# A transformer block with routed experts: five expert blocks computed while the last batch closes, in one program

## The diff under test

Both programs become one, without a barrier; the second one's tiles are laid over tiles of the first that are free by then. When three batches are routed, a first table is made from their counts: only full blocks (128 tokens of one expert), of which there are at least five. These five are loaded, gathered and computed on all engines in between the instructions that close the last batch. The first two use split products, blocks 2 to 4 native fp32 products on unsplit weights. A second table, from all the counts less the blocks already used, gives the other 18 blocks. For this the third batch is closed earlier beside the last one's attention steps, with its modulation on VectorE rather than GpSimd.

```diff
+    EARLY = -(-((B - 1) * S - E * (P - 1)) // P)
+    LATER = TILES - EARLY
+    SPLIT_EARLY = 2
...
+            HT, G, U, AT, Y = O[0], ST[0], ST[1], O[1], X[2]
...
-            CLOSE_T = [None] + [14] * (B - 2) + [12]
+            CLOSE_T = [None] + [14] * (B - 2) + [8]
+            CLOSE_NORM = [None] + [7] * (B - 2) + [5]
+            WO1 = [None] + [4] * (B - 2) + [3]
+            TABLE_AT = 12
...
-            ROUTE[B - 1].append((B - 2, 13))
+            ROUTE[B - 1].append((B - 2, 9))
...
 SyncE
+                sp.wait_ge(early_table, 1)
+                sp.wait_ge(slots_written, 16 * TPB * (B - 1))
+                for i in range(EARLY):
+                    load_idx(i)
                 store_x1(B - 1)
                 store_h2(B - 1)
+
+                sp.wait_ge(table, 1)
+                sp.wait_ge(slots_written, 16 * TPB * B)
+                for i in range(EARLY, TILES):
+                    load_idx(i)
...
 GpSimd
+                close_gate(B - 1)
                 close_slots(B - 2)
+                pool.wait_ge(gb_stored, 16)
+                pool.wait_ge(h2_stored, 16 * (B - 1))
+                gather(0)
+                gather(1)
+                pool.wait_ge(x1_stored, 16 * (B - 1))
+                wait(pool, close_pool, "wo_g", B - 1)
+                gather_residual(0)
+                pool.wait_ge(o_by_row, HEADS * B)
+                gather_residual(1)
+                gather(2)
                 close_rstd(B - 1)
+                gather(3)
+                gather(4)
+                scatter(0)
+                gather_residual(2)
                 close_slots(B - 1)
+                scatter(1)
+                gather_residual(3)
+                pool.wait_ge(zeros_stored, 32)
+                pool.wait_ge(h2_stored, 16 * B)
+                gather(EARLY)
...
 ScalarE
                 beside(B - 1, STEPS - 1)
+                early_split((0, "up"))
+                A(sg[0:1, 0:1], ident[0:1, 0:1], ACT.Silu)
+                early_split((1, "gate"))
                 evacuate_o(B - 1, 1)
+                early_split((1, "up"))
+                rows_hi(0, 0)
+                silu(0)
+                rows_hi(1, 1)
                 close_norm(B - 1)
+                evacuate_a(0)
+                silu(1)
                 close_t(B - 1)
+                rows_full(2)
                 close_lg(B - 1)
...
 VectorE
+                early_split((0, "gate"))
+                early_split((0, "up"))
                 norm(B - 1, HEADS - 1)
+                early_split((1, "gate"))
                 c = B - 1
+                close_x1(c, 0)
+                rows_lo(0, 0)
+                close_x1(c, 1)
                 close_stats(c)
+                rows_lo(1, 1)
+                product(0)
                 close_nmr(c)
+                early_split((1, "up"))
+                close_half_h2(c, 0)
+                close_half_h2(c, 1)
+                product(1)
+                wait(dve, row_pool, "xh", B - 1)
+                output(0, 0, 0)
                 close_route(c)
                 close_slot(c)
+                other_counts()
+                other_tiles()
+                output(0, 1, 1)
+                product(2)
+                output(1, 0, 2)
+                dve.wait_ge(table, 1)
+                early_split((5, "gate"))
...
 TensorE
                 transpose_rows(0, 0, 0)
+                close_wo(c, 1, 1)
                 gate(0, 0)
                 transpose_rows(0, 1, 1)
                 up(0, 0)
+                gate(1, 1)
+                transpose_a(0)
+                up(1, 1)
+                close_t(c)
+                transpose_rows(1, 0, 2)
+                down(0, e_pe[0])
+                close_logits(c)
+                transpose_a(1)
+                close_lgt(c)
+                full_gate(2)
+                close_prefix(c)
+                count(c)
+                transpose_rows(1, 1, 3)
+                down(1, e_pe[1])
+                full_up(2)
+                full_gate(3)
+                transpose_a(2)
+                transpose_rows(2, 0, 4)
+                down(2, e_pe[2])
+                full_up(3)
+                full_gate(4)
+                transpose_a(3)
+                down(3, e_pe[3])
+                pe.wait_ge(table, 1)
+                transpose_rows(2, 1, 5)
+                full_up(4)
+                transpose_a(4)
+                down(4, e_pe[4])
+                gate(1, 5)
+                transpose_rows(3, 0, 6)
+                up(1, 5)
...
+                def full_product(bank, i, weights):
+
+                    for k in range(KD):
+                        last = T.matmul(bank[:, :], full(i)[:, k, :], weights[:, ds(e_pe[i], 1), k, :].rearrange("p e n -> p (e n)"),
+                                        start=(k == 0), stop=(k == KD - 1))
+                    return last
```

More of the change, by code:

```diff
@@ new lines, in build @@
+            RING = 6
+            idx = [sa_(f"idx{j}", [P, 1], i32) for j in range(RING)]
+            flat_k = lambda two: two[:, :, :].rearrange("p k n -> p (k n)")
+            over_i = lambda two: two.rearrange("p (k i) -> p k i", k=KD)
+            heads_of = lambda four, j: over_i(flat_k(four)[:, j * KD * I:(j + 1) * KD * I])
+            wg_hi = [heads_of(qa[0], 0), over_i(flat_k(ka[0]))]
+            wg_lo = [heads_of(qa[0], 1), over_i(flat_k(kb[0]))]
+            wu_hi = [heads_of(qb[0], 0), over_i(flat_k(t_hi))]
@@ new lines, in build @@
+            wu_lo = [heads_of(qb[0], 1), over_i(flat_k(t_lo))]
+            quarter = lambda two, j: flat_k(two)[:, j * D:(j + 1) * D]
+            ht_hi, ht_lo = ([quarter(w_hi, 2 * i_ + j).rearrange("p (k c) -> p k c", k=KD) for j in range(2)] for i_ in range(2))
+            hg = [va[0][:, :, :, :].rearrange("p t g c -> p (t g c)")[:, j * D:(j + 1) * D] for j in range(2)]
+            sg, prod = prob[:, 0, :], prob[:, 1, :]
+            a_t = o_row[:, :, :]
+            yb = [mod_a[:, j, :] for j in range(2)]
@@ L206, in build @@
             counted = sem("counted")
+            early_table, table = sem("early_table"), sem("table")
+            idx_loaded = [sem(f"idx_loaded{j}") for j in range(RING)]
+            gathered = [sem(f"gathered{j}") for j in range(2)]
+            scattered = [sem(f"scattered{j}") for j in range(2)]
+            tr_done, up_done, at_done, down_done = sem("tr_done"), sem("up_done"), sem("at_done"), sem("down_done")
+            gate_done = sem("gate_done")
+            ht_ready, silu_done, a_ready, at_ready, y_ready = (sem("ht_ready"), sem("silu_done"), sem("a_ready"),
+                                                               sem("at_ready"), sem("y_ready"))
+            res_gathered = [sem(f"res_gathered{j}") for j in range(2)]
+            gated = sem("gated")
+            gate_hi_done, gate_split, up_hi_done, up_split, ht_hi_done = (sem("gate_hi_done"), sem("gate_split"), sem("up_hi_done"),
+                                                                          sem("up_split"), sem("ht_hi_done"))
             row_dve = Stage("row_dve", names("st", TPB) + names("ag", TPB) + ["var", "nmr", "nrme", "rinv"])
@@ L277, in wait, with free_at, split_no, steps @@
                     w(eng, stage.sem, stage.after(step, n))
+            assert TILES % 2 == 1 and EARLY % 2 == 1
+            def free_at(i):
+                return i - EARLY + SPLIT_EARLY - 1 if isinstance(i, int) and EARLY <= i < EARLY + 2 else i - 1
+            def split_no(i):
+                return i if isinstance(i, int) and i < EARLY else i - (EARLY - SPLIT_EARLY)
+            def steps(eng, body):
+                body(EARLY + 1, 0, EARLY // 2, (EARLY // 2 + 1, 1, EARLY + 2))
+                with eng.Fori(EARLY // 2 + 1, TILES // 2 - 1) as q:
+                    body(2 * q + 1, 1, q, (q + 1, 0, 2 * q + 2))
+                    body(2 * q + 2, 0, q, (q + 1, 1, 2 * q + 3))
+                q = TILES // 2 - 1
+                body(2 * q + 1, 1, q, (q + 1, 0, 2 * q + 2))
+                body(2 * q + 2, 0, q, None)
+            def expert(engine, i):
+                return nc.values_load(tile_expert[0:1, ds(i, 1)], engines=[engine], min_val=0, max_val=E - 1)
+            def weights_of(tensor, e):
+                return tensor[:, ds(e, 1), :, :].rearrange("p e k i -> p (e k i)")
+            def flat(two):
+                return two.rearrange("p k i -> p (k i)")
             block = att.enter_context(nc.Block())
@@ L501, in _ @@
+                gather(4)
+                scatter(0)
+                gather_residual(2)
                 close_slots(B - 1)
+                scatter(1)
[3 more added lines that the diff above has]
+                gather(EARLY)
+                pool.wait_ge(x1_stored, 16 * B)
+                for i in range(EARLY + 1, TILES + 4):
+                    if i < TILES:
+                        gather(i)
+                    scatter(i - 4)
+                    if i - 2 < TILES:
+                        gather_residual(i - 2)
@@ L517, in _, with silu, evacuate_a, gate_hi @@
```

(112 more changed lines are left out.)

401 lines of the change are left out of this document (164 added, 237 removed).

## The computation

```python
mod = (silu(c) @ wmod).reshape(4, 6, 1, -1)
sa, ca, ga, sb, cb, gb = ...          # ga, gb kept at least 0.25 from zero
h = layernorm(x) * (1 + ca) + sa
x = x + ga * attention(h)             # rms norm, 4 heads of 64, 2 key/value groups, softmax, Wo, residual h
h = layernorm(x) * (1 + cb) + sb
expert = argmax(h @ router_w)         # one of 8 for each token
y = (silu(h @ gate_w[expert]) * (h @ up_w[expert])) @ down_w[expert]   # 256 -> 512 -> 256
out = x + gb * y
```

## Where the time went without the edit

| | before |
|---|---|
| median of 3 runs | 397.07 us (395.82 to 402.27) |
| profiled execution: time, span of the trace | 396.68 us, 395.0 us |
| TensorE busy | 309.7 us (78%) |
| VectorE busy | 229.9 us (58%) |
| ScalarE busy | 200.2 us (51%) |
| GpSimd busy | 170.0 us (43%) |
| mean granted TensorE clock | 0.918 |

### One profiled run, no edit

How to read it: one execution, slowest core, us unless ns; L and a number is a source line. 1 busy time by engine, 2 the same in 40 slices (tenths; PEclk the granted TensorE clock), 3 DMA queues, 4 the chain that set the end, 5 groups by cost and what they waited for, 6 DMA issues and landing times. The chain is left out here.

```text
span 395.0 us, 5391 instructions
## 1 busy us (share of the span) xinstructions
PE 309.7 (78%) x1433; PEld 218.2 (55%) x1434; DVE 229.9 (58%) x484; ACT 200.2 (51%) x368; POOL 170.0 (43%) x142
## 2 busy tenths in 40 slices
PE   3376686598997989989899724029999999999991
PEld 1155353374564646655464412018888888888870
DVE  4644663468356665648341444345777777877850
ACT  2635454555676756464336221055666666666630
POOL 5104145015503860504135230344777777777641
PEclk9958799789999999999999985558999999999998
DMA  7435626960095038203103421013233333333220
GB/s 231 169 97 126 220 97 216 391 263 0 0 291 176 2 102 259 50 5 87 61 14 41 148 53 53 0 28 95 86 84 90 102 106 90 96 105 104 84 68 0
DMA packets 32873, 42.33 MB, mean 107 GB/s; under 512 B 6953, under 2 KB 24493, under 8 KB 32852
## 3 DMA queue, kind: packets, MB, share of 16 engines
q1 hardware_dynamic: 26676, 30.13, 24.7%
q0 software_dynamic: 4560, 11.16, 9.5%
q10 hardware_dynamic: 1616, 0.80, 0.7%
HBM read 33.19 MB, written 11.90 MB: 114 GB/s over the span
## 5 line engine op out<-in xcount | busy, mean ns | idle before, releaser
L1100 PE MATMUL bank<-prob,va 128*65 128x512 f32 x128 | 67.9, 613 | 5.7 <-ACT prob L648 5.6
L1087 PE MATMUL bank<-qa,ka 128*128 128x512 f32 x64 | 51.6, 806 | 2.6 <-DVE qb L745 2.6
L751 DVE TENSOR_REDUCE neg_max<-bank 128x1 f32<-128x512 f32 x64 | 41.5, 685 | 16.7 <-PE bank L994 16.4
L648 ACT ACTIVATE prob<-bank 128x512 f32<-128x512 f32 x64 | 37.9, 593 | 22.5 <-PE bank L1088 22.3
L1308 PE MATMUL fbank<-w_down,a_t 128*128 x184 | 43.5, 379 | 0.8 <-ACT a_t L1342 0.8
L1252 POOL DMA_INDIRECT out_dram<-yb,idx x23 | 31.7, 1378 | 26.1 <-DVE yb L1409 20.1
L1386 DVE TENSOR_TENSOR wg_lo<-w_gate,wg_hi 128x1024 fp32r<-128x1024 f32 x23 | 28.2, 1225 | 24.0 <-issue 14.5
L1237 POOL DMA_INDIRECT hg<-h_d,idx x23 | 31.1, 1350 | 19.0 <-DMA idx<-slots_d 9.1
L1308 PEld LDWEIGHTS fbank<-w_down,a_t 128*128 128x128 f32 x184 | 34.8, 189 | 6.4 <-issue 1.0
L549 ACT ACTIVATE qa<-bank 64x512 fp32r<-64x512 f32 x32 | 19.0, 592 | 33.1 <-PE bank L920 32.5
L1337 ACT ACTIVATE sg<-fbank 128x512 f32<-128x512 f32 x23 | 13.8, 598 | 41.0 <-PE fbank L1283 41.0
(11 more groups left out here) (195 smaller groups left out, 702.5 us busy)
## 6 DMA issues: line engine op xcount, KB each, us to landing
w_gate<-L_ffn_gate_w_dram SPq DMA_DIRECT2D x8, 512.0 KB, 8.1
w_up<-L_ffn_up_w_dram SPq DMA_DIRECT2D x8, 512.0 KB, 8.6
w_down<-L_ffn_down_w_dram SPq DMA_DIRECT2D x8, 512.0 KB, 8.2
xh_d<-w_down SPq DMA_DIRECT2D x4, 512.0 KB, 7.1
x<-xh_d SPq DMA_DIRECT2D x4, 512.0 KB, 5.4
res_d<-mod_d SPq DMA_DIRECT2D x1, 2048.0 KB
res_d<-x SPq DMA_DIRECT2D x4, 512.0 KB, 6.0
h_d<-crow SPq DMA_DIRECT2D x4, 512.0 KB, 3.3
```

Of the source, the lines that this page charges most:

```text
L648: A(prob[:, s % 2, :], ST[s % 2][:, :], ACT.Exp, scale=SCALE).then_inc(exped, 1)
L751: V.tensor_reduce(neg_max[:, i:i + 1], X[2 + i % 2][:, :], AX.X, ALU.max, negate=True).then_inc(prep_dve.sem, 1)
L1087: T.matmul(ST[s % 2][:, :], ka[b % 2][:, hh // HPG, c], qa[b % 2][:, hh, :], start=True, stop=False)
L1100: T.matmul(O[hh % 2][0:DH + 1, :], va[b % 2][:, t, hh // HPG, :], prob[:, s % 2, :], start=(t == 0), stop=(t == TPB - 1)).then_inc(pved, 1)
```

## Expected

The last stretch was taken as TensorE-bound, the one ahead as chain-bound. Five blocks (27.8 us), closing products (4) and stalls (6) from 230.3 us gave 268 us; saving 4 x 5.14 + 2.1 = 22.7 us gave 374 us, range 365 to 384.

## Timing with the edit

The kernel now needs 2.8% less time.

The kernel took 387.51 us (median of 4 runs, 385.32 to 390.06); the kernel before, 399.67 us (median of 4, 395.82 to 403.73). The ratio is 0.9716, with a 95% interval of 0.9652 to 0.9779: faster by 2.8%, about 11 us, half of the 22.7 us that were forecast, and outside the range of 365 to 384 us. The profiled execution took 390.06 us, with a span of 388.3 us; it is the slowest of the four.

What follows compares the result with a forecast made beforehand.

Steps and rivals of the forecast that it cites:

- the loop's price and its count: Loop over expert blocks: each block repeats every 5.14 us, and 18 blocks instead of 22 remain, saving 4 x 5.14 us.
- the step that put this gate product at 268 us: Hand-over to the loop: block 5's first gate product at 230.3 + 37.8 = 268 us, against 270.1 us for its earlier counterpart.
- 31.8 us of TensorE's work: Gap before the loop: five early blocks at 27.8 us plus an estimated 4 us of closing products.
- 6 us of stalls: Gap before the loop: 6 us estimated because VectorE, ScalarE and GpSimd interleave splits, products and gathers with the closing chain.
- The start of the early blocks: After attention: early blocks fill TensorE's gap from the end of the last output projection, 230.3 us.
- The closing chain: Last batch's layer norm, routing and block table: interleaving with early work was covered by the estimated 6 us of stalls.
- The barrier: Between block table and index loads: dropping it removes 7.5 us, part of which the slot scatters need anyway.
- Native products: Three of the five early blocks: native products replace split ones, and each such block needs 0.7 us more.

## Looking back

### Why the prediction was wrong

The direction was right, and so were the loop's price and its count: the loop repeats every 5.17 us (5.14 us before), and 18 blocks follow the first gate product of block 5 where 22 followed that of block 1 before. The four blocks fewer are 4 x 5.14 = 20.6 us. What failed is the step that put this gate product at 268 us, from 230.3 us for the start of the early blocks, 31.8 us of TensorE's work, priced by rows of the loop, and 6 us of stalls. It began at 282.56 us in the trace, 12.5 us later than its counterpart at 270.1 us before, and that took back more than half of the 20.6 us: the spans of the two profiled executions differ by 395.0 - 388.3 = 6.7 us, the medians of all runs by about 12 us (ratio 0.9716, 0.9652 to 0.9779).

The main cause that an edit showed is the order of TensorE's instructions at the hand-over from the five early blocks to the loop. The change puts the wait for the second table and the transpose of block 5's rows ahead of the rest of block 4. TensorE stood still for 3.70 us, and then did block 4's rest at a granted clock of 0.58, its down product in 3.75 us. With only these instructions exchanged, so that block 4's rest came first, the standstill was gone, the same product took 1.97 us, and block 5's gate product began 51.1 us after the transpose of the last attention head, against 57.2 and 55.5 us in two profiled executions of the change: 4.4 to 6.0 us of the 14.6 us miss. The same exchange in a kernel whose early gathers take constant token numbers brought that product from 54.4 to 48.8 us after the last head. The device times don't resolve it: the ratio to the kernel before is 0.9698 (0.9564 to 0.9832) with the exchange and 0.969 (0.9462 to 0.9919) for the change run again. So the price comes from the traces, one execution each.

The miss can be laid out term by term in the change's own trace, from the transpose of the last attention head (the last head) at 225.41 us. The last column is the kernel with block 4's rest first and constant token numbers for the early gathers:

| term | forecast | change | block 4 first, rows known |
|---|---|---|---|
| last head to block 0's rows | 4.9 us | 10.7 us | 8.6 us |
| TensorE busy from there to block 5's gate product | 31.8 us | 38.1 us | 34.6 us |
| TensorE idle in that stretch | 6 us | 8.4 us | 5.6 us |
| sum | 42.7 us | 57.2 us | 48.8 us |

The busy time is that of these windows (columns: window, length, TensorE, weight loads, VectorE, ScalarE, GpSimd, granted clock, DMA), first of the change:

```profile
236.00:282.50 46.50, 38.10 (x152) 24.75 (x153) 22.67 (x62) 13.90 (x26) 20.64 (x21) 0.87 0.35 88
```

And of the kernel in which only block 4's rest was moved first:

```profile
235.80:276.80 41.00, 35.49 (x152) 23.35 (x152) 21.44 (x61) 13.23 (x26) 17.62 (x19) 0.94 0.34 87
```

The same 152 products take 38.10 us at a mean granted clock of 0.87 and 35.49 us at 0.94: part of the "work" term is the clock, which was 0.58 over the 8.7 us behind the standstill. TensorE's idle time is 5.5 us in that kernel, so the forecast's 6 us of stalls came true once the order was mended.

- **The start of the early blocks.** The forecast let them begin when the last output projection was done, at 230.3 us. Block 0's rows came at 236.06 us: the last slot scatter of the third batch is issued at 224.13 us and lands 5.25 us later, the index load takes 1.99 us, the gather 2.77 us. With constant token numbers for these gathers, and so without that wait (the early blocks then compute other rows), block 0's rows were transposed 8.6 us after the last head in place of 10.0 to 10.7 us, and block 5's gate product came 1.1 to 2.8 us earlier; with block 4 first as well, 2.3 us earlier than with that alone. So this looks like a separate loss of about 2 us, near the 1.7 us by which two traces of the change differ.
- **The closing chain.** It was forecast as delayed by some of 6 us of stalls. The last quarter of the last output projection is issued behind the transpose of block 0's rows, and everything after it slid: closing transposes 247.57 us (238.33 before), table 258.6 us (250.7 before). A full reordering that put the closing work first brought the closing transposes to 18.2 us after the last head (20.5 to 22.2 us in the change), but block 5's gate product stayed at 56.0 us, and other holes opened (2.09, 1.63 and 2.67 us on TensorE); with block 4's rest first as well it came at 55.2 us. What the slide alone costs stays open.
- **The barrier.** The forecast named 7.5 us between the table and the index loads, a part of which the slot scatters need anyway; its sum does not use them. From the issue of the last slot scatter to the first index load it was 258.24 - 250.41 = 7.8 us with the barrier and 267.95 - 259.52 = 8.4 us without it: no gain shows in the change. With the closing work first it was 264.86 - 258.22 = 6.6 us, also without the barrier, so the time moves with what else is issued around the scatters. This is read from the traces; no run took the barrier away alone.
- **Native products.** The forecast of 0.7 us more for each such block fits: a pair of native products starts 1.72 us after the one before it, the six split products 1.39 us.

In the best of the runs (block 4 first, rows known) the gate product of block 5 is still 48.8 us after the last head, 6.2 us more than forecast: a start 3.7 us later and 2.8 us more busy time, less 0.4 us of idle time. More than half of the later start is an order on VectorE, which every kernel with the change has: two splits of early weights stand ahead of the last head's norm (the second of them is the first row below). The norm begins 228.08 - 225.41 = 2.7 us after the last head, against 226.23 - 225.79 = 0.4 us in the kernel before. First the change, then the kernel before:

```profile
226.94 1.22 DVE L1151 TENSOR_TENSOR qb<-w_up,qb 128x1024 fp32r<-128x1024 f32 x1
228.08 0.17 DVE L1007 RECIPROCAL inv<-bank 128x4 f32<-128x4 f32 x1
```

```profile
226.23 0.18 DVE L773 RECIPROCAL inv<-bank 128x4 f32<-128x4 f32 x1 [1.24 <-PE bank L1018]
```

Another 1.4 us is the idle time ahead of block 0's rows for which no wait is named. No run moved either of the two. Of the busy time, 1.91 us is the projection's last quarter, which the forecast counted ahead of the start; the rest was not taken apart.

### What to carry to other kernels

Where an engine takes instructions in order, work that fills a gap belongs ahead of the instruction that waits for the gap's end, not behind it: here two lines moved behind three others gave 4.4 to 6.0 us in the traces, too little to show in the medians of four runs. When costing work that is to fill a gap, start from when its first input lands (scatter, index load, gather: 12 us here from the issue of the last slot scatter, 224.13 to 236.06 us), not from when the engine falls idle, and count work behind a standstill like the one here at the lower clock (3.70 us idle, then 0.58 of the full clock). And before counting on a barrier's removal, look for the other waits at the same place: here the slot scatters' landing stood there too, and the way from the last of them to the index loads took 8.4 us without the barrier and 7.8 us with it.

### What the runs showed of the hardware

The slot scatters are 4 DMAs of 128 values each, and the last of the third batch lands 5.25 us after its issue, with the DMA engines busy for a share of 0.01. For the last batch, 259.52 to 267.95 us is 8.4 us to the next index load, with the early blocks' gathers and scatters around it; in two kernels that put the closing work first that way took 6.6 and 6.7 us. The index loads land in 1.99 us. The Trainium skill, page "DMA: Bandwidth & Descriptors", section "Anatomy of one DMA", gives a fixed cost of about 2.0 us for a DMA on GpSimd's path; the slot scatters, on that path, land well above it, and the index loads, on SyncE's, at it.

The clock goes with a spread that has nothing to do with the change. Windows of the changed kernel's profiled execution, in the attention stage (columns as above: TensorE's busy time first, granted clock third from the end):

```profile
125.00:130.00 5.00, 4.25 (x29) 3.58 (x30) 1.85 (x4) 2.66 (x7) 3.17 (x2) 1.00 0.00 0
130.00:140.00 10.00, 10.00 (x42) 5.80 (x41) 7.67 (x15) 8.03 (x21) 7.30 (x4) 1.00 0.12 41
```

The same windows of the kernel with block 4's rest first and constant token numbers, whose attention stage is the same:

```profile
125.00:130.00 5.00, 3.17 (x8) 1.85 (x8) 2.83 (x5) 3.78 (x8) 2.17 (x1) 0.63 0.00 0
130.00:140.00 10.00, 10.00 (x42) 7.41 (x41) 3.03 (x6) 5.29 (x16) 4.73 (x3) 0.67 0.01 2
```

One execution keeps the full clock, and the other has about 0.66 of it for 15 us; its last head is transposed at 231.04 us in place of 225.41. What decides which of the two happens, no run here shows: in the 5 us ahead of these windows TensorE was busy for 3.27 us in the first and for 4.18 us in the second. A fall of the clock far from the change thus goes with 5.6 us, as much as the edits here are worth, which is why the points above are counted from the last head.
